# Selective-scan kernel: four buffers for the groups of states, weight preparation on GpSimd, and a group's turning one step sooner

## The chip, the cores and the metric

One core of one Trainium2 chip runs the whole program. The metric is the time of an execution on the device in microseconds. The profiles show one execution each.

## The reference, cut to what matters

Layer 0 is twelve blocks of a bidirectional selective scan over 1024 tokens of 256 channels, batch 8. Nearly all the time goes there. Layer 1, a wavelet block with attention, follows it once and is not touched.

```python
def _ssm(x, dbc_w, dtp_w, dtp_b, A_log, Dp):
    A = -jnp.exp(A_log)
    dbc = jnp.einsum('bld,ed->ble', x, dbc_w)
    delta, Bm, Cm = jnp.split(dbc, [DT_RANK, DT_RANK + D_STATE], axis=-1)
    delta = jax.nn.softplus(jnp.einsum('blr,dr->bld', delta, dtp_w) + dtp_b)
    dA = jnp.exp(delta[..., None] * A)
    dBu = delta[..., None] * Bm[:, :, None, :] * x[..., None]
    def step(h, inputs):
        dA_t, dBu_t, C_t = inputs
        h = dA_t * h + dBu_t
        y = jnp.einsum('bdn,bn->bd', h, C_t)
        return (h, y)
    ...
    return y + x * Dp

def _block(x, p):
    ...
    xn = (x - mu) / jnp.sqrt(var + LN_EPS) * ln_g + ln_b
    xp = jnp.einsum('bld,ed->ble', xn, pw) + pb
    z = jax.nn.silu(xp)
    xf = jax.nn.softplus(jnp.einsum('bld,ed->ble', xp, cfw) + cfb)
    x1 = _ssm(xf, dbcw, dtpw, dtpb, alog, dp)
    ...
    return x1 * z + x2 * z + skip
```

DIM is 256, D_STATE 16, DT_RANK 32, DEPTH 12.

## The kernel before, in words

Channels lie on the 128 partitions in two halves (`H2`), tokens in two chunks of 512 (`T`). One **item** is one layer of one batch element; there are 96. An item is 64 **steps**: 4 segments `q` (forward over chunk 0 and 1, backward over 1 and 0) times 16 states `n`. Four steps make a **group** `k`, so an item has 16 groups. Every engine runs its own list, written out step by step by `run`: two items unrolled, a loop over pairs of items, two items more. Semaphores tie the lists together.

In step `s`:

- GpSimd makes `du = u * B` for both halves (L790), up to three steps ahead of the scans, from rows `bB` that SyncE loads into a ring of four.
- ScalarE makes the decay factors `psA` in PSUM, one half at a time (`exp_dA`, L660); half `h` needs the scan of the step before to have read its half.
- VectorE scans each half (L845) into `hE`, four states of a group side by side.
- TensorE turns the states of a finished group, a quarter `w` of the group per step in two halves `v` (`turn_half`, L450), `TURN` = 5 steps after the quarter's own scan, into `psT`. ScalarE (26 of 32 halves) or VectorE copies it to `hT` in the next step (`copy_turned`, L617, L824; `COPY`), and a step later TensorE weighs it with the C rows `pick` into `psY` (`weigh`, L478; `WEIGH`). `CLOSE` and `START` are the steps in a segment where `psY` is copied out and where the D term is added through `diagD` (`add_d`, L497).

`hE` has three slots (`SLOTS`). Group number `at` of an item uses slot `at % 3`, but the last one uses slot 1, so that the next item starts with slot 0:

```python
def last_in_slot(at):
    return {0: -4, 1: -1, 2: -2, 15: 13}.get(at, at - 3)
```

A group's first scan waits until the last group in its slot is turned. Segments 1 and 3 go on from the end of segments 0 and 2. The slot may be taken by then, so ScalarE copies the last column of each group of segments 0 and 2 to `state` (`save_states`, L607), and the scans read it from there.

Between the steps lies the **dense** work of the items around: norm, projections, softplus, `u`, the way back. The table `AT` says in which step TensorE issues each, `DO` when the others work on it (t is the step, a half stands for its first half, 64 more is the next item). TensorE's results for it go through two banks `psD`, in the order of `USES`. Per item ScalarE also makes `expA` (L689), `negA` (L700), scales the rows of `w` by the gain of the norm (L712), and makes `diagD` (L694).

## Time and profile before

| | us |
|---|---|
| median of three runs | 19710.41 |
| lowest and highest | 19688.53 and 19712.8 |
| the profiled execution | 19717.4 |
| span of its trace | 19715.4 |

Engines in the profile: PE is TensorE (PEld its weight loads), DVE VectorE, ACT ScalarE, POOL GpSimd, SP SyncE. A time of an engine is the union of its instructions; instructions of one engine overlap by about a tenth of a microsecond, so what one occupies is read from the start of the next.

### The profile page before, as it was taken

What the parts mean: (1) busy time and instruction counts of PE and PEld (TensorE: products, weight loads), DVE (VectorE), ACT (ScalarE), POOL (GpSimd) and SP (SyncE); (2) the same over time, 40 slices, a digit from 0 to 9 for tenths busy, and PEclk for the clock granted to TensorE, in tenths of its full rate; (3) what the DMA queues carried; (4) which work ended last, traced back from release to release, by engine and by line L of the source; (5) the groups of instructions that cost most, each with busy time, mean ns of one, the idle gap of its engine ahead of it and who ended that gap; (6) DMA issues with size and microseconds to landing.
All of it is one profiled execution on the core that took longest, in us unless ns stands there. A gap on an engine that the chain in (4) does not pass through costs nothing. (4 is left out here: it accounts for less than half of the span.)

```text
span 19715.4 us, 402750 instructions
## 1 busy us (share of the span) xinstructions
PE 17165.9 (87%) x117033; PEld 9563.8 (49%) x117033; DVE 17194.0 (87%) x16357; ACT 17723.7 (90%) x30673; POOL 17111.3 (87%) x7300
## 2 busy tenths in 40 slices
PE   7888888888888888888888888888888888888886
PEld 4444444444444444444444444444444444444443
DVE  7888888888888888888888888888888888888897
ACT  7999999999999989999999989999899999999895
POOL 7888888888888888888888888888888988888894
PEclk9999999999999999999999999999999999999998
DMA  4444444444344433344343434444343444444443
GB/s 138 129 127 129 127 126 130 127 127 125 129 128 128 127 126 126 125 130 130 126 128 126 130 126 126 128 130 127 123 130 128 127 129 126 127 127 128 126 128 105
DMA packets 1502687, 2507.10 MB, mean 127 GB/s; under 512 B 345552, under 2 KB 345952, under 8 KB 1486688
## 3 DMA queue, kind: packets, MB, share of 16 engines
q1 hardware_dynamic: 1500128, 2477.15, 39.8%
q8 instruction: 1097, 17.97, 0.4%
q14 instruction: 1462, 11.98, 0.2%
HBM read 2337.97 MB, written 146.99 MB: 126 GB/s over the span
## 5 line engine op out<-in xcount | busy, mean ns | idle before, releaser
L790 POOL TENSOR_TENSOR du<-u,bB 128x1024 f32<-128x1024 f32 x6144 | 14446.8, 2382 | 1193.0 <-DVE hE L845 1185.0
L450 PE MATMUL psT<-const,hE 128*128 128x128 f32 x49152 | 8106.2, 296 | 1965.8 <-ACT hT L617 1372.7
L660 ACT ACTIVATE psA<-delta,negA 128x512 f32<-128x512 f32 x12288 | 8742.8, 713 | 875.8 <-DVE hE L845 713.0
L450 PEld LDWEIGHTS psT<-const,hE 128*128 128x128 f32 x49152 | 5642.6, 148 | 6529.7 <-ACT hT L617 3451.1
L845 DVE TENSOR_TENSOR_SCAN hE<-psA,du 128x512 f32<-128x512 f32 x6144 | 7162.4, 1210 | 1500.7 <-ACT psA L660 1100.0
L845 DVE TENSOR_TENSOR_SCAN hE<-psA,state,du 128x512 f32<-128x512 f32 x6144 | 7536.4, 1271 | 801.1 <-ACT psA L660 752.0
L617 ACT ACTIVATE hT<-psT 128x512 f32<-128x512 f32 x9984 | 6117.9, 613 | 452.9 <-PE psT L450 446.3
L478 PE MATMUL psY<-hT,pick 128*32 128x256 f32 x49152 | 4335.6, 426 | 192.7 <-ACT hT L617 174.1
L478 PEld LDWEIGHTS psY<-hT,pick 128*32 128x32 f32 x49152 | 1364.1, 150 | 2704.3 <-issue 1517.2
L567 PE MATMUL psD<-xp,w 128*128 128x512 f32 x3072 | 1693.3, 635 | 1.8 <-ACT xp L736 1.7
L824 DVE TENSOR_SCALAR hT<-psT 128x512 f32<-128x512 f32 x2304 | 1532.2, 665 | 60.3 <-PE psT L450 55.6
L805 POOL TENSOR_TENSOR delta<-delta,a_dt 128x1024 f32<-128x1024 f32 x384 | 912.4, 2376 | 716.6 <-ACT a_dt L752 707.4
L579 PE MATMUL psD<-rows,w 32*128 32x512 f32 x1536 | 1008.7, 740 | 227.7 <-DVE x_res L879 164.0
L558 PE MATMUL psD<-xc,w 128*128 128x512 f32 x1536 | 869.3, 651 | 3.2 <-DVE xc L865 2.7
L802 POOL TENSOR_TENSOR xf<-xf,a_conv 128x1024 f32<-128x1024 f32 x192 | 453.9, 2364 | 378.0 <-ACT a_conv L752 378.0
L681 ACT ACTIVATE delta<-psD,w 128x512 f32<-128x512 f32 x768 | 530.8, 691 | 89.7 <-PE psD L579 68.4
L682 ACT ACTIVATE a_conv<-psD,w 128x512 f32<-128x512 f32 x768 | 560.7, 730 | 0.0
L682 ACT ACTIVATE a_dt<-psD,w 128x512 f32<-128x512 f32 x768 | 533.9, 695 | 0.0
L567 PEld LDWEIGHTS psD<-xp,w 128*128 128x128 f32 x3072 | 496.1, 203 | 24.0 <-ACT xp L736 14.6
L802 POOL TENSOR_TENSOR xb<-xb,a_conv 128x1024 f32<-128x1024 f32 x192 | 458.1, 2386 | 44.3 <-ACT a_conv L752 44.3
L810 POOL TENSOR_TENSOR u<-delta,xf 128x1024 f32<-128x1024 f32 x192 | 456.6, 2378 | 15.5 <-POOL delta L805 15.2
L575 PE MATMUL psD<-xf,w 128*128 128x512 f32 x768 | 458.7, 685 | 6.1 <-POOL xf L802 6.1
(114 smaller groups left out, 11203.5 us busy)
## 6 DMA issues: line engine op xcount, KB each, us to landing
bB<-b_rows SPq DMA_DIRECT2D x6144, 256.0 KB, 3.5
pick<-c_rows SPq DMA_DIRECT2D x1536, 256.0 KB, 3.8
w<-w_in SPq DMA_DIRECT2D x96, 1047.0 KB, 4.9
xc<-x_layers SPq DMA_DIRECT2D x192, 512.0 KB, 4.2
x_res<-x_layers SPq DMA_DIRECT2D x192, 512.0 KB, 5.2
x_layers<-x_res SPq DMA_DIRECT2D x192, 512.0 KB, 5.2
b_rows<-rows SPq DMA_DIRECT2D x384, 32.0 KB, 3.1
c_rows<-spread SPq DMA_DIRECT2D x384, 32.0 KB, 3.1
```

The lines of the kernel that those rows point to most:

```text
L450: return pe.matmul(out, data, ident, start=start, stop=stop, is_transpose=True, skip_group_check=True)
L478: mm = pe.matmul(psY[b * STRIP:(b + 1) * STRIP, w, :], pick[:, k, :, 4 * w + b], hT[:, slot(4 * k + w), b // 2, b % 2, :], start=False, st ...
L567: mm = pe.matmul(out, w[par][:, at_w:at_w + P], xp[:, c, h, :], start=(h == 0), stop=(h == H2 - 1))
L579: mm = pe.matmul(out, w[par][96:P, W_DT + e * P:W_DT + (e + 1) * P], rows[96:P, :], start=True, stop=True)
L617: nc.scalar.activation(hT[:, slot(4 * k + w), v, :, :].rearrange("p b c -> p (b c)"), psT[:, v, :], ACT.Copy).then_inc(hT_act, 1)
L660: nc.scalar.activation(psA[:, h, :], delta[:, q % 2, h, :], ACT.Exp, scale=negA[par][:, h, n:n + 1]).then_inc(dA_ready, 1)
L682: nc.scalar.activation(size, psD[bank][:, :], ACT.Abs, bias=bias).then_inc(psd_free[bank], 1)
L790: nc.gpsimd.tensor_tensor(du[:, s % 4, :, :], u[:, q % 2, :, :], bB[:, ring, :].unsqueeze(1).broadcast_to([P, H2, T]), ALU.mult).then_inc( ...
L802: nc.gpsimd.tensor_tensor(xd, xd, a_conv[:, :, :], ALU.add).then_inc(sp_done, 1)
L805: nc.gpsimd.tensor_tensor(delta[:, q % 2, :, :], delta[:, q % 2, :, :], a_dt[:, :, :], ALU.add).then_inc(sp_done, 1)
L824: dve.tensor_scalar(hT[:, slot(4 * k + w), 1, :, :].rearrange("p b c -> p (b c)"), psT[:, 1, :], 1.0, None, ALU.mult).then_inc(hT_dve, 1)
L845: dve.tensor_tensor_scan(way(out[:, h, :]), way(psA[:, h, :]), way(du[:, s % 4, h, :]), initial, ALU.mult, ALU.add).then_inc(scan_done, 1)
```

## The change

- `TURN` is 4: TensorE begins with a group right behind its last scan. `COPY`, `WEIGH`, `CLOSE` and `START` follow.
- `hE` has one buffer for each group of a segment. A group's first scan waits for the turning of the same group of the segment before, and the scans of segments 1 and 3 read their start from `hE` itself. `state`, its copies and its semaphore are gone. `hT` keeps its three slots.
- `negA`, the scaling of `w` (one instruction of 128x512 for two of 128x256) and `diagD` (128x256 for two of 128x128) are done by GpSimd. `minus` holds -1.
- `AT` and `DO` have new numbers, most of them half a step or a step off.

```diff
--- before.py
+++ after.py
@@ -32,7 +32,7 @@
 GROUPS = 4
 BIG = GROUPS * SEGS
 DILATE = T + BLKS
-TURN = 5
+TURN = 4
 COPY = TURN + 1
 WEIGH = TURN + 2
 CLOSE = (TURN, TURN + 2)
@@ -54,23 +54,23 @@
-AT = {"bias0": 13, "bias1": 25, "mean0": 19, "var0": 25, "proj00": 31, "proj01": 32, "conv00": 36, "conv01": 37,
...
-      "log1": 45.5, "rstd1": 47.0, "norm1": 47.5, "bias0": 16.0, "bias1": 26.0, "neg0": 9.5, "neg1": 11.0,
-      "diag": 64.0, "silu": 77.0, "proj00": 31.5, "proj01": 33, "proj10": 52.5, "proj11": 53.5, "conv00": 38.5,
...
-      "exp_dt0": 53.0, "log_dt0": 54.5, "add_dt0": 58, "u0": 58, "rows0": 47, "perm0": 47.5, "conv10": 55.0,
...
+AT = {"bias0": 17, "bias1": 24, "mean0": 18, "var0": 25, "proj00": 30, "proj01": 32, "conv00": 35, "conv01": 37,
...
+      "log1": 45.0, "rstd1": 46.0, "norm1": 47.5, "bias0": 17.5, "bias1": 28.5, "neg0": 10.0, "neg1": 25, "diag": 59,
...
+      "log_dt0": 55.0, "add_dt0": 58, "u0": 58, "rows0": 47.0, "perm0": 48.5, "conv10": 56.0, "conv11": 57,
...
+      "back10": 121.5, "back11": 122.5, "new00": 137.5, "new01": 141.0, "new10": 123.5, "new11": 123.5, "gw": 28}
...
@@ -161,10 +161,10 @@
         spread = sb("spread", [2 * N, STRIP, BLKS])
         bB = sb("bB", [P, B_RING, T])
         du = sb("du", [P, 4, H2, T])
-        hE = sb("hE", [P, SLOTS, H2, T, 4])
+        hE = sb("hE", [P, GROUPS, H2, T, 4])
         hT = sb("hT", [P, SLOTS, 2, 2, C])
         pick = sb("pick", [P, GROUPS, STRIP, BLKS])
-        state = sb("state", [P, GROUPS, H2, 4])
+        minus = sb("minus", [P, 1])
         y_save = sb("y_save", [P, TB, C])
         y_out = sb("y_out", [P, TB, C])
 
@@ -208,7 +208,6 @@
         hT_act = sem("hT_act")
         hT_dve = sem("hT_dve")
         weighed = sem("weighed")
-        state_saved = sem("state_saved")
         y_saved = sem("y_saved")
         y_copied = sem("y_copied")
 
@@ -295,15 +294,6 @@
         def last_in_slot(at):
 
             return {0: -4, 1: -1, 2: -2, 15: 13}.get(at, at - 3)
-
-        def slot_of(q, k):
-
-            return slot(GROUPS * q + k)
-
-        def same_slot(i, q, k):
-
-            last = last_in_slot(GROUPS * q + k)
-            return (i, *divmod(last, GROUPS)) if last >= 0 else (i - 1, *divmod(last + BIG, GROUPS))
 
         def pairs_before(i, q, k, w):
 
@@ -462,7 +452,7 @@
                 for b in range(2):
                     at = (4 * w + 2 * v + b) * STRIP
                     for h in range(H2):
-                        states = hE[:, slot_of(q, k), h, at:at + STRIP, :]
+                        states = hE[:, k, h, at:at + STRIP, :]
                         mm = turn(psT[:, v, b * C + h * P:b * C + (h + 1) * P],
                                   states.rearrange("p t n -> p (t n)"), start=True, stop=True)
                 mm.then_inc(turned, 1)
@@ -595,18 +585,11 @@
                     follow(ITEMS, 0, 0, s, lambda part: None)
 
             pe.wait_ge(const_loaded, 16)
-            pe.wait_ge(ones_set, 2)
+            pe.wait_ge(ones_set, 3)
             run(pe, step, dense, tail)
 
         @block.scalar
         def _(act):
-            def save_states(i, q, k):
-
-                end = T - 1 if q == 0 else 0
-                wait(act, scan_done, 2 * (i * STEPS + N * q + 4 * k + 4))
-                nc.scalar.activation(state[:, k, :, :], hE[:, slot_of(q, k), :, end, :],
-                                     ACT.Copy).then_inc(state_saved, 1)
-
             def copy_turned(i, q, k, w, v):
 
                 if on_vector(k, w, v) or not exists(i):
@@ -646,10 +629,6 @@
                 others(0)
                 exp_dA(par, q, m, 1, g)
                 copy_turned(*now, 1)
-                if m % 4 == 1:
-                    _, qp, kp, _ = place(i, q, m, 5)
-                    if qp % 2 == 0:
-                        save_states(i, qp, kp)
                 for half in range(2):
                     if m == CLOSE[half]:
                         close(i, q, half)
@@ -687,17 +666,6 @@
                     wait(act, w_loaded[par], loads(j, par, 16))
                     wait(act, prep_done, j)
                     nc.scalar.activation(expA[:, :], w[par][:, W_A:W_A + H2 * N], ACT.Exp).then_inc(expA_done, 1)
-                if t == DO["diag"]:
-                    wait(act, d_done, 2 * SEGS * j)
-                    wait(act, w_loaded[par], loads(j, par, 16))
-                    for h in range(H2):
-                        a = nc.scalar.activation(diagD[:, h, :], ident, ACT.Copy,
-                                                 scale=w[par][:, W_D + h:W_D + h + 1])
-                    a.then_inc(diag_done, 1)
-                if t == DO["neg1"]:
-                    wait(act, expA_done, j + 1)
-                    wait(act, dA_ready, 2 * (j - 1) * STEPS)
-                    nc.scalar.activation(negA[par][:, :, :], expA[:, :], ACT.Copy, scale=-1.0).then_inc(prep_done, 1)
                 for e in range(H2):
                     if t == DO[f"bias{e}"]:
                         bank = bank_of(j, par, f"bias{e}")
@@ -706,12 +674,6 @@
                         wait_freed(act, j - 1, 1 - par, "proj11")
                         nc.scalar.activation(pbias[:, e:e + 1], psD[bank][:, 0:1], ACT.Identity,
                                              bias=w[par][:, W_PB + e:W_PB + e + 1]).then_inc(psd_free[bank], 1)
-                        if e == 1:
-                            for h in range(H2):
-                                rows_w = w[par][:, W_PROJ + h * C:W_PROJ + (h + 1) * C]
-                                a = nc.scalar.activation(rows_w, rows_w, ACT.Copy,
-                                                         scale=w[par][:, W_G + h:W_G + h + 1])
-                            a.then_inc(gw_done, 1)
                 for c in range(2):
                     if t == DO[f"square{c}"]:
                         wait_freed(act, j, par, f"mean{c}")
@@ -795,6 +757,23 @@
             def dense(j, par, t, part):
                 if part == 0:
                     return
+                if t == DO["neg1"]:
+                    wait(pool, expA_done, j + 1)
+                    wait(pool, dA_ready, 2 * (j - 1) * STEPS)
+                    nc.gpsimd.tensor_tensor(negA[par][:, :, :].rearrange("p h n -> p (h n)"), expA[:, :],
+                                            minus[:, :].broadcast_to([P, H2 * N]), ALU.mult).then_inc(prep_done, 1)
+                if t == DO["gw"]:
+                    wait_use(pool, j, "bias1")
+                    rows_w = w[par][:, W_PROJ:W_PROJ + H2 * C].rearrange("p (h c) -> p h c", h=H2)
+                    nc.gpsimd.tensor_tensor(rows_w, rows_w,
+                                            w[par][:, W_G:W_G + H2].unsqueeze(2).broadcast_to([P, H2, C]),
+                                            ALU.mult).then_inc(gw_done, 1)
+                if t == DO["diag"]:
+                    wait(pool, d_done, 2 * SEGS * j)
+                    wait(pool, w_loaded[par], loads(j, par, 16))
+                    nc.gpsimd.tensor_tensor(diagD[:, :, :], ident.unsqueeze(1).broadcast_to([P, H2, P]),
+                                            w[par][:, W_D:W_D + H2].unsqueeze(2).broadcast_to([P, H2, P]),
+                                            ALU.mult).then_inc(diag_done, 1)
                 for q in range(SEGS):
                     xd = xf[:, q, :, :] if q < 2 else xb[:, q - 2, :, :]
                     if t == DO[f"add_conv{q}"]:
@@ -810,6 +789,8 @@
                         nc.gpsimd.tensor_tensor(u[:, q % 2, :, :], delta[:, q % 2, :, :], xd,
                                                 ALU.mult).then_inc(u_done, 1)
 
+            pool.wait_ge(ones_set, 3)
+            pool.wait_ge(const_loaded, 16)
             run(pool, step, dense, lambda s: None)
 
         @block.vector
@@ -831,17 +812,14 @@
                 wait(dve, du_done, g + 1)
                 if isinstance(i, int) and i == 0 and s == 0:
                     dve.wait_ge(zeros_stored, 16 * SEGS)
-                ip, qp, kp = same_slot(i, q, m // 4)
+                k = m // 4
                 if m % 4 == 0:
-                    wait(dve, turned, 8 * groups_before(ip, qp, kp) + 8)
-                if m % 4 == 0 and qp % 2 == 0:
-                    wait(dve, state_saved, (ip * 2 + qp // 2) * GROUPS + kp + 1)
-                elif m % 4 == 0 and q % 2:
-                    wait(dve, state_saved, (i * 2 + q // 2) * GROUPS + m // 4 + 1)
-                out = hE[:, slot_of(q, m // 4), :, :, m % 4]
+                    wait(dve, turned, 8 * groups_before(*before(i, q), k) + 8)
+                end = T - 1 if q == 1 else 0
+                out = hE[:, k, :, :, m % 4]
                 for h in range(H2):
                     wait(dve, dA_ready, 2 * g + 1 + h)
-                    initial = state[:, m // 4, h, m % 4:m % 4 + 1] if q % 2 else 0.0
+                    initial = hE[:, k, h, end, m % 4:m % 4 + 1] if q % 2 else 0.0
                     dve.tensor_tensor_scan(way(out[:, h, :]), way(psA[:, h, :]), way(du[:, s % 4, h, :]),
                                            initial, ALU.mult, ALU.add).then_inc(scan_done, 1)
                     if h == 0:
@@ -894,6 +872,7 @@
 
             dve.memset(ones[:, :], 1.0 / C).then_inc(ones_set, 1)
             dve.memset(eps[:, :], 1e-5).then_inc(ones_set, 1)
+            dve.memset(minus[:, :], -1.0).then_inc(ones_set, 1)
             dve.memset(hE[:, 0, :, :, :], 0.0).then_inc(zeros_set, 1)
             run(dve, step, dense, tail)
```

On ScalarE, in item 1 at steps 25 to 27 of the list before: `pbias` is the projection's bias, `psA` the decay factors, `hT` a copy of turned states.

```order
466 L617 ACTIVATE hT<-psT 128x512
467 L752 ACTIVATE a_conv<-a_conv 128x1024
468 L660 ACTIVATE psA<-delta,negA 128x512
469 L617 ACTIVATE hT<-psT 128x512
470 L707 ACTIVATE pbias<-psD,w 128x1
471 L712 ACTIVATE w<-w 128x256 x2
472 L660 ACTIVATE psA<-delta,negA 128x512
473 L617 ACTIVATE hT<-psT 128x512
```

The same place after. The `log` of the variance (L684) comes ahead of `pbias` now.

```order
445 L639 ACTIVATE psA<-delta,negA 128x512
446 L684 ACTIVATE psD<-psD,eps 128x512
447 L639 ACTIVATE psA<-delta,negA 128x512
448 L600 ACTIVATE hT<-psT 128x512
449 L675 ACTIVATE pbias<-psD,w 128x1
450 L689 ACTIVATE psD<-psD 128x512
451 L639 ACTIVATE psA<-delta,negA 128x512
452 L600 ACTIVATE hT<-psT 128x512
```

The two rows on `w` are gone from it, and `pbias` stands with the next operation on the variance.

On GpSimd, in item 1, steps 24 to 28, with the waits, before:

```order
115 L805 TENSOR_TENSOR delta<-delta,a_dt 128x1024 [waits sp_ready]
116 L790 TENSOR_TENSOR du<-u,bB 128x1024 [waits scan_done,b_loaded1]
117 L810 TENSOR_TENSOR u<-delta,xb 128x1024 [waits du_done,sp_done]
118 L790 TENSOR_TENSOR du<-u,bB 128x1024 [waits scan_done,b_loaded2]
119 L790 TENSOR_TENSOR du<-u,bB 128x1024 [waits scan_done,b_loaded3]
120 L790 TENSOR_TENSOR du<-u,bB 128x1024 [waits scan_done,b_loaded0]
121 L802 TENSOR_TENSOR xb<-xb,a_conv 128x1024 [waits sp_ready]
122 L790 TENSOR_TENSOR du<-u,bB 128x1024 [waits scan_done,b_loaded1]
```

and after:

```order
121 L784 TENSOR_TENSOR delta<-delta,a_dt 128x1024 [waits sp_ready]
122 L752 TENSOR_TENSOR du<-u,bB 128x1024 [waits scan_done,b_loaded1]
123 L763 TENSOR_TENSOR negA<-expA,minus 128x32 [waits dA_ready,expA_done]
124 L752 TENSOR_TENSOR du<-u,bB 128x1024 [waits scan_done,b_loaded2]
125 L752 TENSOR_TENSOR du<-u,bB 128x1024 [waits scan_done,b_loaded3]
126 L789 TENSOR_TENSOR u<-delta,xb 128x1024 [waits du_done,sp_done]
127 L752 TENSOR_TENSOR du<-u,bB 128x1024 [waits scan_done,b_loaded0]
128 L781 TENSOR_TENSOR xb<-xb,a_conv 128x1024 [waits sp_ready]
129 L768 TENSOR_TENSOR w<-w 128x512 [waits psd_ready]
130 L752 TENSOR_TENSOR du<-u,bB 128x1024 [waits scan_done,b_loaded1]
```

The rows on `negA` and `w` are new; `u` stands a product later, and `w` waits for a matmul of TensorE that reads the unscaled rows.

On VectorE, in item 1, around steps 48 and 49, with the waits, before:

```order
126 L845 SCALAR_TENSOR_TENSOR hE<-psA,du 128x512 [waits dA_ready]
127 L845 SCALAR_TENSOR_TENSOR hE<-psA,state,du 128x512 [waits state_saved,dA_ready,turned,du_done]
128 L865 TENSOR_TENSOR xc<-xc,psD 128x1024 [waits sq_done,rstd_done]
129 L887 TENSOR_SCALAR spread<-psD 32x16x32 [waits rows_stored,rows_set]
130 L845 SCALAR_TENSOR_TENSOR hE<-psA,state,du 128x512 [waits dA_ready]
131 L845 SCALAR_TENSOR_TENSOR hE<-psA,state,du 128x512 [waits dA_ready,du_done]
132 L824 TENSOR_SCALAR hT<-psT 128x512 [waits weighed,turned]
```

and after:

```order
128 L823 SCALAR_TENSOR_TENSOR hE<-psA,hE,du 128x512 [waits dA_ready,turned,du_done]
129 L805 TENSOR_SCALAR hT<-psT 128x512 [waits weighed,turned]
130 L843 TENSOR_TENSOR xc<-xc,psD 128x1024 [waits sq_done,rstd_done]
131 L823 SCALAR_TENSOR_TENSOR hE<-psA,hE,du 128x512 [waits dA_ready]
132 L823 SCALAR_TENSOR_TENSOR hE<-psA,hE,du 128x512 [waits dA_ready,du_done]
133 L865 TENSOR_SCALAR spread<-psD 32x16x32 [waits rows_stored,rows_set]
134 L823 SCALAR_TENSOR_TENSOR hE<-psA,hE,du 128x512 [waits dA_ready]
135 L823 SCALAR_TENSOR_TENSOR hE<-psA,hE,du 128x512 [waits dA_ready,du_done]
```

`state_saved` is gone from the first scan, the copy to `hT` stands in step 48, and `spread` has moved from between the scans of step 48 to between those of step 49.

## Rows read from the trace of the kernel before

**Rows 1.** The page: span, and busy time of each engine (share of the span).

```profile
span 19715.4 us, 402750 instructions
...
PE 17165.9 (87%) x117033; PEld 9563.8 (49%) x117033; DVE 17194.0 (87%) x16357; ACT 17723.7 (90%) x30673; POOL 17111.3 (87%) x7300
```

**Rows 2.** Busy us (instructions) of PE, PEld, DVE, ACT, POOL; TensorE clock, DMA share, GB/s.

```profile
5000.00:6000.00 1000.00, 880.49 (x6014) 489.83 (x6014) 876.98 (x830) 909.62 (x1574) 881.19 (x377) 0.93 0.40 127
10000.00:10013.00 13.00, 10.22 (x73) 5.40 (x72) 9.91 (x10) 12.52 (x22) 9.76 (x5) 1.00 0.66 220
```

**Rows 3.** The activation that makes `z`, all instances: durations, first and last start.

```profile
L763 ACT ACTIVATE z<-xp x96: 1910/1911/1914, 134.1 to 19335.8; 128x2048 f32<-128x2048 f32 x96
```

**Rows 4.** Who waited for whom: us in total, times, longest.

```profile
DVE hE L845 <- ACT psA L660: 1852.1, 2197, 21.1
...
ACT psA L660 <- DVE hE L845: 713.0, 1132, 2.1
...
ACT hT L617 <- PE psT L450: 446.3, 482, 2.6
...
DVE hE L845 <- PE psT L450: 305.7, 279, 4.3
...
DVE hE L845 <- POOL du L790: 114.7, 100, 1.4
```

**Rows 5.** Groups by line: busy us, mean ns, idle before and releaser.

```profile
L790 POOL TENSOR_TENSOR du<-u,bB 128x1024 f32<-128x1024 f32 x6144 | 14446.8, 2382 | 1193.0 <-DVE hE L845 1185.0 <-DMA bB<-b_rows 3.4
...
L858 DVE TENSOR_TENSOR xc<-xc,psD 128x1024 f32<-128x1024 f32 x192 | 229.5, 1195 | 49.9 <-PE psD L546 49.9
...
L700 ACT ACTIVATE negA<-expA 128x32 f32<-128x32 f32 x96 | 27.2, 284 | 0.0
```

**Rows 6.** ScalarE in order of time, three places: start, us, instruction.

```profile
10025.04 0.24 ACT L607 ACTIVATE state<-hE 128x8 f32<-128x8 f32 x1
10025.13 1.09 ACT L752 ACTIVATE a_conv<-a_conv 128x1024 f32<-128x1024 f32 x1
...
10078.04 1.00 ACT L712 ACTIVATE w<-w 128x256 f32<-128x256 f32 x2
10078.84 0.78 ACT L660 ACTIVATE psA<-delta,negA 128x512 f32<-128x512 f32 x1
...
10198.44 0.69 ACT L694 ACTIVATE diagD<-const,w 128x128 f32<-128x128 f32 x2
```

**Rows 7.** Scans that waited for a slot, and ScalarE behind the last.

```profile
10009.81 3.45 DVE L845 TENSOR_TENSOR_SCAN hE<-psA,du 128x512 f32<-128x512 f32 x3 [2.30 <-PE psT L450]
...
10130.51 3.45 DVE L845 TENSOR_TENSOR_SCAN hE<-psA,du 128x512 f32<-128x512 f32 x3 [0.40 <-PE psT L450]
...
10182.48 3.63 DVE L845 TENSOR_TENSOR_SCAN hE<-psA,state,du 128x512 f32<-128x512 f32 x3 [0.24 <-PE psT L450]
...
10183.80 0.69 ACT L660 ACTIVATE psA<-delta,negA 128x512 f32<-128x512 f32 x1 [1.22 <-DVE hE L845]
```

**Rows 8.** All engines around step 48, in order of time.

```profile
10139.52 1.21 DVE L845 TENSOR_TENSOR_SCAN hE<-psA,du 128x512 f32<-128x512 f32 x1
...
10140.84 0.66 PE L450 MATMUL psT<-const,hE 128*128 128x128 f32 x4
...
10141.83 1.19 DVE L865 TENSOR_TENSOR xc<-xc,psD 128x1024 f32<-128x1024 f32 x1
...
10142.94 1.00 DVE L887 TENSOR_SCALAR spread<-psD 32x512 f32<-32x512 f32 x1
...
10145.08 0.69 ACT L660 ACTIVATE psA<-delta,negA 128x512 f32<-128x512 f32 x1 [1.93 <-DVE hE L845]
```

**Rows 9.** GpSimd from step 28, and around the addition at step 61.

```profile
10079.40 14.02 POOL L790 TENSOR_TENSOR du<-u,bB 128x1024 f32<-128x1024 f32 x6
10093.92 2.38 POOL L790 TENSOR_TENSOR du<-u,bB 128x1024 f32<-128x1024 f32 x1 [0.50 <-DVE hE L845]
...
10182.66 2.35 POOL L802 TENSOR_TENSOR xf<-xf,a_conv 128x1024 f32<-128x1024 f32 x1 [3.28 <-ACT a_conv L752]
```

More of the change, by code:

```diff
@@ L54 @@
 W_COLS = W_A + H2 * N
-AT = {"bias0": 13, "bias1": 25, "mean0": 19, "var0": 25, "proj00": 31, "proj01": 32, "conv00": 36, "conv01": 37,
[3 rows of a table removed]
+AT = {"bias0": 17, "bias1": 24, "mean0": 18, "var0": 25, "proj00": 30, "proj01": 32, "conv00": 35, "conv01": 37,
[3 rows of a table added]
       "back00": 137, "back01": 138}
-DO = {"center0": 22.0, "square0": 23.0, "log0": 28.5, "rstd0": 29.0, "norm0": 29.5, "center1": 39.5, "square1": 41.5,
[11 rows of a table removed]
+DO = {"center0": 21.0, "square0": 23.5, "log0": 28.0, "rstd0": 28.5, "norm0": 29.0, "center1": 40.0, "square1": 41.5,
[11 rows of a table added]
 USES = sorted(AT, key=lambda name: (AT[name] % STEPS, -(AT[name] // STEPS)))
```

22 rows, old and new, of tables (AT, DO) are left out of this document.

## The prediction

> **What bounds the kernel now.** First the page's busy row: four engines are busy between 87% and 90% of a span of 19715.4 us, ScalarE most [rows 1]. No engine is full, so the time is made by one of them at a time, with handovers. Second, the length of one item: `z` is written once per item, 96 times, the first at 134.1 and the last at 19335.8, so an item takes (19335.8 - 134.1) / 95 = 202.1 us, and 96 of them are nearly the whole kernel [rows 3]. In a stretch in the middle ScalarE works 909.6 of 1000 us, which is 183.8 us of an item, with 18.3 us idle; the other three are near 177 to 178 [rows 2].
>
> Third, the waits, divided by 96 [rows 4]. VectorE's scans wait 19.3 us per item for the decay factors `psA` that ScalarE makes, while ScalarE waits 7.4 us for scans (713.0) and 4.6 us for TensorE's turned states `psT`. So the commonest case is: ScalarE is late, VectorE stands. What shortens ScalarE's list shortens the item wherever ScalarE is not itself waiting soon after. The scans also wait 3.2 us per item for TensorE to finish turning the group whose `hE` slot they want.
>
> **State copies gone.** Eight per item. One lasts 0.24 us, but ScalarE overlaps its instructions: the operation behind it starts 0.09 us after it (10025.04 to 10025.13) [rows 6]. So each is worth 0.1 us, 0.8 in all.
>
> **Weight preparation leaves ScalarE.** By starts again: the two scalings of `w` 0.80 us (10078.04 to 10078.84), the two `diagD`, lasting 0.69 together, 0.59 without the overlap of 0.1 with what follows [rows 6]; `negA` lasts 284 ns [rows 5] and by the same overlap costs about 0.12. Together 1.5 us. With the copies ScalarE's list is 2.3 us per item shorter. All of `w` and `diagD` lies where VectorE is waiting for ScalarE or ScalarE runs without a gap; the state copies and `negA` lie partly just ahead of a wait of ScalarE, and there they only lengthen the wait. I count 0.8 + 0.6 from the first, half of 0.9 from the second: 1.9 us; ends 0 and 2.3.
>
> **The same work on GpSimd.** No GpSimd operation of these shapes is in the trace. The nearest row is `du`, 1024 columns, 2382 ns [rows 5]. By columns, 512 of `w` cost 1.19 us, 256 of `diagD` 0.6, 32 of `negA` 0.07: 1.9 us. If the cost were fixed per instruction it would be 3 x 2.38 = 7.1. I take 1.9, since the same engine's operations at 1024 columns all agree and nothing shows a fixed part. It lands on an engine with 24 us idle per item. Behind `w` (step 28, right behind the addition to `xb` that ends at 10079.4) six products run without a gap and then GpSimd waits 0.50 us for the scans again, being as far ahead as its ring lets it [rows 9]; behind `diagD` (step 59) it waits 3.28 us for `a_conv` two steps later anyway [rows 9]. So 0 on the path; with no cover, 1.9 per item. What is queued behind is `du`, and for that the scans would wait. The PE's `proj00` waits for the scaled `w`, two steps (6 us) later.
>
> The Trainium skill ("GPSIMD Engine Reference", 4.1 Engine selection) says that two-input elementwise work does not belong on GpSimd, about half as fast as VectorE. The rows agree on the ratio: 2382 ns against 1195 for 1024 columns [rows 5]. By that rule the move swaps 1.5 us of ScalarE for 1.9 us and loses 0.4 us per item, 38 us in all, if both engines were on the path; the idle time in [rows 9] is why I don't follow it. [...]
>
> **Four group buffers.** With three slots, the group at steps 60 to 63 and the second group of an item take a slot used only two groups before, so their first scan waits until the last turn, which runs in the same step. The 279 waits are about three per item [rows 4]: 2.30, 0.40 and 0.24 us in this item [rows 7]. Four slots put four groups (16 steps) between, and the last turn is then 9 steps old; this wait goes to zero. Its worth is another matter. Under the 2.30 ScalarE is busy 12.52 of 13.00 us [rows 2]: VectorE, let go earlier, would meet `psA` unmade. Behind the 0.24 ScalarE waits 1.22 for the scan [rows 7], so there it counts, and the 0.40 likewise. I take 0.6 us per item; ends 0 and 3.2.
>
> **Turning one step sooner.** TensorE's first turn of a group now needs the scan that ended one step back instead of two. In the trace of before, TensorE's turn in such a step starts 0.11 us behind that scan: it ended at 10139.52 + 1.21 = 10140.73, the turn began at 10140.84 [rows 8]. The turn waits there for ScalarE's copy that follows the same scans, so the new wait is met just before the old one: 0. It is thin, though. The copies, the weighing and the additions through `diagD` move with it; no operation is added. The chain is a step (3 us) shorter, once, at the end. The loads of `pick` on SyncE's queue find their buffer free one step earlier, and the row loads behind them lose nothing.
>
> **The tables.** Most entries move by half a step or one. One move has a visible price: before, `xc` (10141.83 to 10142.94: 1.11 us) and `spread` (1.00 long, 0.9 without the overlap) both stand between the two scans of step 48, and ScalarE then waits 1.93 us [rows 8]. After, `spread` stands one step later, between other scans, so each delay is half as long and ScalarE has its own work to cover it. I take half: 0.9 us (ends 0 and 1.9). The rest I take at 0; I can't price each from the trace.
>
> **Sum.** 1.9 + 0.6 + 0.9 = 3.4 us per item, 96 x 3.4 = 326, and 3 at the end. The profiled execution took 19717.4: 19717 - 329 = 19388. The median of the runs is 7 lower, so 19380, 1.7% faster.
>
> **Rivals.** (A) All stalls pay: the freed time is handed round, so that 2.3 + 3.2 + 1.9 = 7.4 us per item go, 710 in all: 19000. For it: ScalarE's 18 us idle are half handovers that shift when anything does. Against: the 12.52 of 13.00.
> (B) The relief is off the path: ScalarE waits longer for scans and `psT`, since TensorE and VectorE keep their lists at 177 us plus handovers. TensorE's turns wait for ScalarE's copies, and those for the turns, a circle that nothing in the change shortens. Then 0 to 0.4 us per item: 19690.
> (C) Slower: the thin margin of the turn. 16 first turns per item now wait for the scan in front. If the scans come later relative to TensorE than now, each wait delays the turn, the copy on ScalarE and every exponential behind that copy. It decides from 3.4 / 16 = 0.21 us per group; half a half-turn's 0.66, 0.33 us, makes 5.3 us, net +1.9 per item: 19890. For it: 0.11 us. Against: the copy and the exponential behind it leave about a microsecond before the next scan needs them.
> (D) GpSimd becomes late: 1.9 us (or up to 7.1) per item reach the scans. At 1.9 it eats half of the gain: 19560. It takes a lead of GpSimd below its extra 1.2 us at step 28, and there it was at the end of its ring four operations later.
>
> **Chances.** Forecast with its own range 19200 to 19600, including (D): 0.66. (A) 0.12, (B) 0.08, (C) 0.14. Within 0.2% (39 us) is about what a measurement of this kernel can't tell from no change. So faster 0.78, same 0.08, slower 0.14. The range takes (A) and most of (B) in: 19000 to 19690.
>
> **What would show it.** Right: scans waiting for TensorE's `psT` near zero instead of 305.7 us; ScalarE's busy time down by about 200 us; the scans' wait for `psA` down from 1852; ScalarE's waits for scans about equal or less. GpSimd's three operations near 1.2, 0.6 and 0.1 us; scans waiting for `du` still near the 114.7 us of now [rows 4]. A row "TensorE waits for scan" of more than some 300 us would speak for (C), scans waiting for `du` over 300 us for (D). The prediction is wrong if the item stays at 202 us, with the time that ScalarE is spared returning as idle time in front of `psA` and `hT`.

## The result, and the profile after

The changed kernel takes 19772.49 us in the median of seven runs (19757.24 to 19782.31), beside 19710.41 for the kernel before in the same session: ratio 1.0034, 95% interval 1.0022 to 1.0046. It is slower by 0.34%; the forecast was 19380 and faster.

The page of the changed kernel, span and busy times, against [rows 1]:

```profile
span 19780.5 us, 400685 instructions
...
PE 16902.8 (85%) x117033; PEld 9483.9 (48%) x117033; DVE 17180.7 (87%) x16358; ACT 17567.9 (89%) x29425; POOL 17285.1 (87%) x7588
```

ScalarE was relieved of 156 us (17723.7 before), and the span grew by 65. The view of `z`, against [rows 3], gives (19399.2 - 139.4) / 95 = 202.7 us per item, 0.6 more than before:

```profile
L725 ACT ACTIVATE z<-xp x96: 1912/1915/1923, 139.4 to 19399.2; 128x2048 f32<-128x2048 f32 x96
```

The waits of the changed kernel, against [rows 4] (total us, times, longest):

```profile
DVE hE L823 <- ACT psA L639: 2341.7, 2732, 21.0
...
ACT psA L639 <- DVE hE L823: 1035.1, 1985, 1.8
...
ACT hT L600 <- PE psT L440: 318.3, 519, 2.6
...
DVE hE L823 <- POOL du L752: 43.4, 98, 1.4
...
PEld psT L440 <- DVE hE L823: 17.1, 33, 1.3
```

The scans' wait for a slot (305.7 before) is gone: there is no such row. But **both** waits of the handshake over `psA` grew: VectorE for ScalarE by 490 us, ScalarE for VectorE by 322. The two engines stand for one another by turns. TensorE waits for a scan 17.1 us in all. The third term of the forecast's sum, `spread` out of the way of `xc`, brought nothing. VectorE, then ScalarE, around step 48 of an item, the place of [rows 8]:

```profile
10384.90 1.28 DVE L823 TENSOR_TENSOR_SCAN hE<-psA,hE,du 128x512 f32<-128x512 f32 x1
10386.10 0.66 DVE L805 TENSOR_SCALAR hT<-psT 128x512 f32<-128x512 f32 x1
10386.68 1.21 DVE L843 TENSOR_TENSOR xc<-xc,psD 128x1024 f32<-128x1024 f32 x1
10387.81 2.45 DVE L823 TENSOR_TENSOR_SCAN hE<-psA,hE,du 128x512 f32<-128x512 f32 x2
```

```profile
10389.12 0.69 ACT L639 ACTIVATE psA<-delta,negA 128x512 f32<-128x512 f32 x1 [1.70 <-DVE hE L823]
```

`spread` has left the gap between the two scans, but a copy `hT` of VectorE has taken its place beside `xc`: 0.58 us (10386.10 to 10386.68) for 0.9. ScalarE still waits 1.70 us, for 1.93. That copy stood one step later before. It was moved by `TURN`, and the forecast hadn't looked at it. Nor did the move of `spread` bring anything where the copies kept their steps, as the account at the end shows.

### The profile page after: what moved, and what is told of

Read it like the earlier page. It is cut to its first block and busy times, and to the rows that moved or that the text cites. A ratio compares the mean times of both kernels' runs of the same rounds, so it can differ in the third digit from the quotient of the medians.

```text
span 19780.5 us, 400685 instructions
## 1 busy us (share of the span) xinstructions
PE 16902.8 (85%) x117033; PEld 9483.9 (48%) x117033; DVE 17180.7 (87%) x16358; ACT 17567.9 (89%) x29425; POOL 17285.1 (87%) x7588
## 5 line engine op out<-in xcount | busy, mean ns | idle before, releaser
L440 PE MATMUL psT<-const,hE 128*128 128x128 f32 x49152 | 7990.9, 294 | 2169.9 <-ACT hT L600 1574.1
L639 ACT ACTIVATE psA<-delta,negA 128x512 f32<-128x512 f32 x12288 | 8706.5, 712 | 1211.9 <-DVE hE L823 1035.1
L440 PEld LDWEIGHTS psT<-const,hE 128*128 128x128 f32 x49152 | 5564.5, 146 | 6632.0 <-ACT hT L600 3828.5
L823 DVE TENSOR_TENSOR_SCAN hE<-psA,hE,du 128x512 f32<-128x512 f32 x6144 | 7531.3, 1269 | 706.0 <-ACT psA L639 680.8
L600 ACT ACTIVATE hT<-psT 128x512 f32<-128x512 f32 x9984 | 6085.0, 610 | 442.1 <-PE psT L440 318.3
L557 PE MATMUL psD<-xp,w 128*128 128x512 f32 x3072 | 1587.7, 599 | 1.7 <-ACT xp L698 1.7
L548 PE MATMUL psD<-xc,w 128*128 128x512 f32 x1536 | 805.4, 608 | 3.2 <-DVE xc L843 2.8
L536 PE MATMUL psD<-xc,ones 128*128 128x512 f32 x768 | 473.0, 703 | 198.0 <-ACT a_conv L661 166.1
```

Of the source, the lines that this page charges most:

```text
L440: return pe.matmul(out, data, ident, start=start, stop=stop, is_transpose=True, skip_group_check=True)
L557: mm = pe.matmul(out, w[par][:, at_w:at_w + P], xp[:, c, h, :], start=(h == 0), stop=(h == H2 - 1))
L600: nc.scalar.activation(hT[:, slot(4 * k + w), v, :, :].rearrange("p b c -> p (b c)"), psT[:, v, :], ACT.Copy).then_inc(hT_act, 1)
L639: nc.scalar.activation(psA[:, h, :], delta[:, q % 2, h, :], ACT.Exp, scale=negA[par][:, h, n:n + 1]).then_inc(dA_ready, 1)
L823: dve.tensor_tensor_scan(way(out[:, h, :]), way(psA[:, h, :]), way(du[:, s % 4, h, :]), initial, ALU.mult, ALU.add).then_inc(scan_done, 1)
```

## The experiments

First come the four parts of the change, alone and taken back one at a time; then the question that they raised, in which steps VectorE's copies stand. Every kernel was timed beside the kernel before, which took 19702 to 19713 us in the four sessions, and all kernels compute the whole reference. "Kernel before" or "changed kernel" says what an edit starts from.

**Each part by itself, from the kernel before.** Four group buffers, no `state` and no copies of it:

```diff
-        hE = sb("hE", [P, SLOTS, H2, T, 4])
+        hE = sb("hE", [P, GROUPS, H2, T, 4])
```

> The kernel before with four group buffers alone: no state copies on ScalarE, scans of segments 1 and 3 start from hE, old tables, TURN 5, weight preparation on ScalarE. Theory T (the structure gains, the new tables lose it again): scans' waits for psT 305.7 to near 0, ScalarE 0.8 us per item shorter, time 60 to 200 us below before. Theory H (time spared on one engine comes back as handover, wherever it is spared): waits for psT go to 0 and the scans' waits for psA rise by as much, time within 40 us of before. Theory C (the late turn of TURN 4 costs): faster too, as nothing is turned sooner here.

19611.93 us, ratio 0.9952 (0.9938 to 0.9966): 90 us, 0.9 per item. The slot waits fell from 305.7 to 37.2 us and 77 us of state copies (0.8 per item by the forecast's count) went too, so about two thirds of the stall, or more, came back as other waits. Theory T's range holds.

`negA`, the scaling of `w` and `diagD` on GpSimd as in the change (at steps 25, 28 and 59):

```diff
-                            for h in range(H2):
-                                ...
-                                a = nc.scalar.activation(rows_w, rows_w, ACT.Copy, ...
+                if t == DO["gw"]:
+                    nc.gpsimd.tensor_tensor(rows_w, rows_w, ...
```

> The kernel before with the weight preparation on GpSimd alone, in the steps of the changed kernel (negA 25, w 28, diagD 59); all else, tables and TURN too, as before. Theory T: 1.5 us per item off ScalarE counts, time 80 to 150 us below before. Theory H: within 40 us. GpSimd late: above before, with scans waiting for du over 200 us instead of 114.7.

19653.44 us, 0.9975 (0.9966 to 0.9984): 48 us, 0.5 per item, where 1.5 us of ScalarE's list had gone. That is between the ranges of the two theories.

`TURN` alone:

```diff
-TURN = 5
+TURN = 4
```

> The kernel before with TURN 4 alone. Theory C: VectorE's copies to hT move from steps 1 and 3 of a group to 0 and 2 and meet other dense work, and TensorE's first turn waits for the scan in front: 100 to 500 us above before. Theory T: within 60 us, since the rows of before had the turn begin behind the scan anyway.

20290.55 us, 1.0297 (1.0283 to 1.0311). This is the big one: the edit that the forecast priced at zero costs 589 us by itself, more than theory C's range. The waits of its profiled execution (20350.86 us, 60 above the median):

```profile
DVE hE L845 <- ACT psA L660: 2739.6, 2929, 21.1
...
ACT psA L660 <- DVE hE L845: 1166.9, 1939, 2.5
...
DVE hE L845 <- PE psT L450: 16.5, 37, 2.0
```

The same two rows grew as in the changed kernel, more strongly, and the scans' wait for a slot fell to 16.5 us, as the last turn of a group comes a step earlier. So `TURN` does what it says, and loses elsewhere.

The new `AT` and `DO` alone:

```diff
-AT = {"bias0": 13, "bias1": 25, "mean0": 19, ...
+AT = {"bias0": 17, "bias1": 24, "mean0": 18, ...
```

> The kernel before with the new numbers of AT and DO alone (the entry gw unused: ScalarE scales w right behind bias1, at 28.5). Theory T: 150 to 500 us above before. Theory H and theory C: within 60 us.

19974.11 us, 1.0140 (1.0124 to 1.0155). Here the scans' wait for a slot doubled:

```profile
DVE hE L845 <- PE psT L450: 622.0, 191, 4.0
```

**Is it the turning, or the copies that come with it?** `COPY` is `TURN + 1`, and VectorE does the second half of quarter 3, and of quarter 1 of even groups. With `TURN` 5 these copies fall in the second and fourth step of every four (steps 1 and 3 modulo 4), with `TURN` 4 in the first and third. The other quarters can be given to VectorE so that its copies keep their steps at `TURN` 4:

```diff
-    return v == 1 and (w == 3 or w == 1 and k % 2 == 0)
+    return v == 1 and (w == 0 or w == 2 and k % 2 == 0)
```

> TURN 4 alone, three slots, old tables, but VectorE takes other halves of psT, so that its copies stand in the same steps as before the change (steps 1 and 3 of a group instead of 0 and 2) and ScalarE's lighter steps too. Theory P (phase: the table of dense work is laid around the steps in which VectorE copies, and TURN moves these steps): most of the 3% of TURN 4 alone is gone, time within 150 us of before. Theory L (lag: TensorE, ScalarE and VectorE are coupled one step closer, wherever the copies stand): it stays 400 us or more above before.

19741.49 us, 1.0013 (1.0004 to 1.0022): of the 589 us about 550 are back, as theory P has it. Turning early costs nearly nothing here; what costs is the step in which VectorE copies.

**The changed kernel taken back in parts.** With `TURN` 5:

> The changed kernel with TURN 5 again: four buffers, preparation on GpSimd, new tables. If the new tables are made for TURN 4 (they cost 1.4% with TURN 5 and three slots): near 19700 + 275 - 140, 19780 to 19900, no better than the changed kernel's 19772. If the new tables are good for the new structure: below 19600.

19419.72 us, 0.9850 (0.9836 to 0.9863). With `TURN` 4 and the tables of before:

> The changed kernel with the old tables (only negA 25, w 28 and diagD 59 as in the change): TURN 4, four buffers, preparation on GpSimd. If the parts add up: before + 2.97% - 0.48% - 0.25%, near 20140; so the new tables are worth 370 us at TURN 4. If TURN 4 costs through the three slots: under 19800.

20127.02 us, 1.0208 (1.0194 to 1.0221), as the sum of the parts has it. With both of before, so that buffers and GpSimd's work are left:

> Before with four buffers and preparation on GpSimd, TURN 5 and the old tables. If the two add up: -0.48% - 0.25%, near 19560, better than both kernels. Theory H (spared time comes back as handover): near 19610, no better than the buffers alone.

19642.70 us, 0.9962 (0.9949 to 0.9976). The two don't add: beside four buffers GpSimd's work gains nothing (19611.93 without it, in another session; the intervals overlap). `TURN` 4 costs 484 us between these last two kernels. The three give the account of the change in its own surroundings, from 19713: buffers and GpSimd -70, new tables -223, `TURN` +353 (the last across two sessions; by the ratios 363). The first two lead to 19420, close to the 19380 that was forecast for all, but by luck: the first gained 170 us less than its forecast (2.5 us per item), the second 137 more (0.9).

**The same edit in the changed kernel**, VectorE's copies in their old steps:

> The changed kernel, TURN 4 kept, with VectorE taking other halves of psT so that its copies stand in steps 1 and 3 of a group, as in the kernel before. Phase theory: the 1.8% by which the changed kernel lies above its own version with TURN 5 (19420) are the steps of VectorE's copies, so 19380 to 19480. Rival (the closer coupling of TURN 4 costs): it stays above 19650.

19604.73 us, 0.9949 (0.9936 to 0.9963): 168 of the 353 us return, between the two theories. For the rest the traces show a second mover: `CLOSE` is made from `TURN` too, and ScalarE's copy of `psY` (medians of 594 to 659 ns in the traces of this kernel and of the one with `TURN` 5) went from steps 5 and 7 of a segment to 4 and 6. ScalarE has such work in three segments of four, so in six steps of an item (4, 6, 20, 22, 52, 54). In all six its list, taken as below, is 0.5 to 0.6 us longer in this kernel than with `TURN` 5, and in five of them it was the longer list already. That lengthens the sum of the longer lists by 2.9 us per item; 1.9 us are measured. No run moves `CLOSE` alone, so its share is argued, not shown. In the kernel before the same move, with the copies in their old steps, came with 29 us.

**The other way round:** buffers as in the first experiment, `TURN` 5, but VectorE's copies put into the steps where `TURN` 4 has them:

```diff
-    return v == 1 and (w == 3 or w == 1 and k % 2 == 0)
+    return v == 1 and (w == 2 or w == 0 and k % 2 == 0)
```

> The kernel with four buffers alone (TURN 5, old tables, 19612) with VectorE's copies moved to steps 0 and 2 of a group, where TURN 4 puts them, and nothing else. Phase theory: it loses what TURN 4 loses, 400 to 600 us: 20000 to 20200. Rival (coupling): within 100 us of 19612.

20390.71 us, 1.0344 (1.0330 to 1.0358): 779 us over the first experiment (19611.93), more than forecast, with no operation added and no turn moved. One place shows why. VectorE with the copies in their old steps, by start and length: the scans of step 16 and the first of step 17, a copy, the next scans:

```profile
10203.66 3.63 DVE L820 TENSOR_TENSOR_SCAN hE<-psA,hE,du 128x512 f32<-128x512 f32 x3
10207.21 0.67 DVE L802 TENSOR_SCALAR hT<-psT 128x512 f32<-128x512 f32 x1
10207.80 3.62 DVE L820 TENSOR_TENSOR_SCAN hE<-psA,hE,du 128x512 f32<-128x512 f32 x3
```

No waits. And with the copy a step earlier, between the scans of step 16; VectorE to the first scan of step 18, and then ScalarE in step 17:

```profile
10598.71 1.28 DVE L820 TENSOR_TENSOR_SCAN hE<-psA,hE,du 128x512 f32<-128x512 f32 x1 [0.78 <-ACT psA L638]
10599.91 0.67 DVE L802 TENSOR_SCALAR hT<-psT 128x512 f32<-128x512 f32 x1
10600.49 3.64 DVE L820 TENSOR_TENSOR_SCAN hE<-psA,hE,du 128x512 f32<-128x512 f32 x3
10604.78 1.28 DVE L820 TENSOR_TENSOR_SCAN hE<-psA,hE,du 128x512 f32<-128x512 f32 x1 [0.66 <-ACT psA L638]
```

```profile
10601.80 0.69 ACT L638 ACTIVATE psA<-delta,negA 128x512 f32<-128x512 f32 x1 [0.57 <-DVE hE L820]
10602.43 0.58 ACT L599 ACTIVATE hT<-psT 128x512 f32<-128x512 f32 x1
```

VectorE copies in the step in which ScalarE has little (ScalarE waits 0.57 us for it), and in the next, where ScalarE has much and now one copy more, VectorE waits 0.66.

**The theory: a step lasts as long as the longer list.** `psA` has one buffer for each half. The exponential of step s+1 waits for the scan of the same half in step s, and each scan for its exponential; neither engine can be a step ahead. So a step costs the longer of two lists: ScalarE's from exponential to exponential, and VectorE's from scan to scan, each by its starts with the waits taken off. Both lists can be taken from the traces for each of the 64 steps, as means over items 4 to 91, and the longer ones summed. In us, for steps 16 and 17 of the last two kernels:

```
                                  step 16        step 17       sum of the
                               ACT    DVE     ACT    DVE      longer lists
copies in their old steps      2.32   2.37    2.94   2.95        5.32
copies a step earlier          1.97   2.97    3.46   2.44        6.43
```

The pair lasts 5.32 and 6.07 us in the two traces (a part of a step's lead carries over). And over all 64 steps, beside what an item of the profiled execution took:

```
us per item                                   longer lists   measured
kernel before                                        199.6      202.4
first experiment (buffers)                           198.8      201.1
  ... copies moved                                   209.4      209.3
GpSimd's work alone                                  198.2      201.4
TURN 4 alone                                         208.5      208.8
  ... copies in their old steps                      200.0      203.4
changed kernel                                       202.9      203.0
  ... TURN 5                                         199.6      199.3
  ... tables of before                               207.0      206.7
  ... tables of before, TURN 5                       197.4      201.8
  ... copies in their old steps                      202.5      201.2
new tables alone                                     200.5      204.9
  ... and four buffers                               200.3      199.6
  ... and GpSimd's work                              199.9      204.7
```

(The profiled executions of `TURN` 4 alone, and of it with the copies in their old steps, lie 0.6 and 0.8 us per item above their medians.)

The sum is no bound (a lead of part of a step can be carried over), and it leaves out every wait but that for `psA`. The tables alone stall 6.5 us per item for slots. From the kernel before to the changed one it rises by 3.3 us and the item by 0.6, as the 3.2 us of slot waits are gone. For the edits to `TURN` and to the copies in this table it has the sign each time, and the size between a quarter and twice: 8.9 us for the 6.4 of `TURN` alone, 10.6 for 8.2 with the copies moved, 9.6 for 4.9 with the tables of before, 3.3 for 3.7 with the new ones, 0.4 for 1.8 with the copies put back in the changed kernel. For the new tables beside four buffers it has the wrong sign (197.4 to 199.6, where the item goes from 201.8 to 199.3): their gain lies in waits outside the lists. These rows were worked out after their runs; the kernels below that place the copies anew were forecast by the theory.

**Why the parts don't add.** The new tables with four buffers, without GpSimd's work and with `TURN` 5:

> New tables and four buffers, TURN 5, preparation on ScalarE (w scaled at 28.5). If the 1.4% that the new tables cost alone are stalls for slots (psT waits 622 us with them): near 19500. If they come from the late scaling of w on ScalarE: above 19800.

19462.84 us, 0.9877 (0.9861 to 0.9892). And with GpSimd's work but three slots:

> New tables and preparation on GpSimd, TURN 5, three slots with state copies. If the tables' loss is stalls for slots: still near 19850, with psT waits near 600 us. If it is the late scaling of w on ScalarE: below 19650.

19938.92 us, 1.0115 (1.0100 to 1.0131), scans waiting 567.8 us for slots. Both come out as stalls for slots, and not as the late scaling of `w`. So the buffers are worth 90 us with the tables of before and 511 with the new ones (19974 to 19463). The new tables lose with three slots and gain with four.

**Using it.** If the list decides, VectorE's 24 copies of an item belong in steps in which ScalarE has much and VectorE little. In the changed kernel:

```diff
+ON_STEPS = [3, 4, 6, 8, 9, 14, 15, 17, 19, 22, 24, 25, 33, 36, 37, 39, 41, 42, 50, 52, 54, 55, 56, 57]
+def on_vector(q, k, w, v):
+    return v == 1 and (N * q + 4 * k + w + COPY) % STEPS in ON_STEPS
```

> The changed kernel (TURN 4) with the same number of copies on VectorE, 24 of 128 per item, but in the steps 3, 4, 6, 8, 9, 14, 15, 17, 19, 22, 24, 25, 33, 36, 37, 39, 41, 42, 50, 52, 54 to 57, chosen so that the sum over the steps of the longer list (ScalarE's between its exponentials, VectorE's between scans) is least: 191.4 us per item where the changed kernel has 202.9. Theory M (a step costs the longer list): 193 to 197 us per item, 18800 to 19200. Rival (the turns and their circle with the copies bind): no better than 19500.

18803.92 us, 0.9545 (0.9532 to 0.9558), at the lower end of theory M's range. It is 4.9% faster than the changed kernel by the same instructions, 24 halves changing places, and the fastest of all kernels here. Its page, a stretch of 1000 us against [rows 2], and the two waits:

```profile
PE 16562.8 (88%) x117033; PEld 9401.6 (50%) x117033; DVE 17136.1 (91%) x16358; ACT 17468.7 (93%) x29425; POOL 17267.0 (92%) x7588
```

```profile
5000.00:6000.00 1000.00, 887.90 (x6304) 505.28 (x6304) 914.24 (x868) 939.30 (x1583) 928.05 (x409) 0.95 0.44 134
```

```profile
DVE hE L828 <- ACT psA L644: 1135.2, 1698, 21.1
...
ACT psA L644 <- DVE hE L828: 338.7, 742, 1.4
```

Busy times are those of the changed kernel within 0.6% on ScalarE and VectorE, 2% on TensorE; 1207 us of waiting for `psA` went on VectorE and 696 on ScalarE. The longer lists sum to 190.3 us, measured 192.7. The same places with `TURN` 5:

> The same with TURN 5, the copies in the same steps. Theory M: within 60 us of the one with TURN 4, since TURN in itself costs nothing. If TURN 4 has a price of its own: 100 us or more below it.

18860.74 us, 0.9571 (0.9558 to 0.9584): with the copies in the same steps, `TURN` 4 is the faster by 57 us, within theory M's 60 (longer lists 190.6 us, measured 193.4).

**The opposite end:** no copy on VectorE (`return False`), with `TURN` 4 and with 5:

> The changed kernel (TURN 4) with all copies of psT on ScalarE, none on VectorE. Theory M: the sum of the longer lists is 201.0 us per item against 202.9, so although ScalarE has 11.5 us more per item the time is not above the changed kernel's 19772: 19550 to 19800. If ScalarE's busy time sets the time: 20500 or more.

> The same with TURN 5. Theory M: within 60 us of the one with TURN 4 (sums 200.0 and 201.0 us, which differ by the copies out of psY and the table). If TURN 4 has a price of its own: 100 us or more below it.

19535.58 us, 0.9916 (0.9903 to 0.9930), and 19618.44 us, 0.9957 (0.9944 to 0.9971). The first page:

```profile
PE 16612.3 (85%) x117033; PEld 9349.1 (48%) x117033; DVE 15908.6 (82%) x14054; ACT 18484.0 (95%) x31729; POOL 17282.1 (89%) x7588
```

ScalarE, the busiest engine, is given 916 us more, and the kernel is 237 us faster than the changed one. No reading by the busiest engine explains that. The list does: where ScalarE is nearly always the late one, no step is lengthened by VectorE's copy (ScalarE waits for scans 227.8 us, for 1035.1). The longer lists of the two sum to 199.7 and 199.1 us, measured 200.1 and 201.3. The first kernel is 14 us below theory M's range. The second misses: `TURN` 4 is again faster, by 83 us where 60 were the limit, and the lists have the sign wrong. What turning early gains in these two pairs no run shows.

## Why the prediction was wrong, step by step

- **"Turning one step sooner: 0" is the step that failed.** In the changed kernel's surroundings it costs 353 us, 3.7 per item, and alone 589. The forecast costed what `TURN` makes TensorE wait for, and there it was right: the turns wait 17.1 us for scans. It wrote that the copies "move with it; no operation is added" and stopped. What it left out: six copies of VectorE per segment go to the step before. VectorE has 0.58 us more in the step that each enters, and ScalarE, which copies both halves in the step that it leaves, about 0.5 us more there. With `TURN` 4 alone VectorE has the longer list in 20 of the 24 steps entered, ScalarE in 22 of the 24 left (9 and 13 in the kernel before). Moving 0.58 and 0.5 us so in the lists of the kernel before lengthens their sum by 10.5 us, an estimate from its trace that has the sign and is above the 6.4 measured. The moved `CLOSE` seems to add to it.
- **The frame, "ScalarE is late, VectorE stands"**, was an average. 19.3 and 7.4 us of waiting per item in [rows 4] stood side by side, and the second is no leftover: it comes from the steps in which VectorE's list is the longer. Relief of ScalarE pays in the others.
- **ScalarE's relief and the buffers: 2.5 us per item forecast, 0.7 measured** (70 us). Alone, buffers with the state copies gone gave 0.9 and GpSimd's work 0.5; together less than their sum. GpSimd's work counted 0.5 with the new tables as well (19462.84 to 19419.72, across two sessions). Beside four buffers and the tables of before it gained nothing though the longer lists fell by 1.4 us, and a stall at the end of the loop grew: step 63 took 4.2 us more than its longer list, for 2.3 with the buffers alone. Its rows stand below.
- **The tables: 0.9 forecast, 2.3 measured** beside the new buffers and `TURN` 5. The one place that was priced gave nothing, in the changed kernel and in those with `TURN` 5 too: steps 48 and 49 take 7.27 us together in the kernel before and 7.29 with the new tables alone. `spread` lengthens VectorE's list of step 49 (2.95 to 3.81 us) by what it takes off that of step 48 (4.32 to 3.48), and VectorE has the longer list in both, so nearly nothing of the delay was hidden. The gain came from places priced at 0. From the tables of before to the new ones, with all else of the change and `TURN` 5, the time beyond the longer list falls from 2.1 to 0.3 us in step 51, from 1.6 to 0.6 in step 39, and from 4.2 to 2.5 in steps 63 and 0 together. That last part is the stall at the end of the loop shown below, so up to 1.7 of the 2.3 us may be no merit of the tables. Beside the buffers alone they gain 1.6 (19611.93 to 19462.84).
- **GpSimd was right.** Its three operations last 1.05, 0.62 and 0.25 us for 1.2, 0.6 and 0.07 forecast, and scans waiting for `du` fell from 114.7 to 43.4 us. The fall isn't the move's: they wait 115.0 us with the move alone, 51.4 with `TURN` 4 alone, and 219.0 in the changed kernel with `TURN` 5 (217.1 there without the move). (D) is out. The Trainium skill ("GPSIMD Engine Reference", 4.1 Engine selection) puts two-input elementwise work on VectorE, as GpSimd takes about twice as long. No run here tests that choice, since the work came from ScalarE. The loss of 38 us that the forecast drew from it, for the case that both engines are on the path, didn't come: the move gained 48 us alone.
- **The slot waits went** as forecast, and the 2.30 us one was, as argued, mostly hidden.
- **(C) had the sign and neither the mechanism nor the size.** Its mark, TensorE waiting over 300 us for scans, isn't there. (A) and (B) ended at a gain or at no change for the whole, and it was neither.
- **The stated sign of failure came true**: the item at 202 us, the spared time back in front of `psA`. But most of that wait is the price of `TURN`: it is 1789.8 us with `TURN` 5 and 2341.7 with 4. In front of `hT` it did not return (446.3 to 318.3).

One gap between the theory and the times can be traced in part. In the changed kernel with the tables of before and `TURN` 5 the longer lists sum to 197.4 us and 201.8 are measured. The trace shows where most of the 4.4 us lie: 4.2 in step 63, 2.1 in step 51 (ScalarE waits there for `psT`), 1.6 in step 39 (scans wait for `du`), less what is made good elsewhere. The last two were there before (1.7 and 1.6), and step 63 had 2.2. Step 63 of every second item ends a turn of the loop over pairs. ScalarE there, in this kernel and in the kernel before:

```profile
8147.94 0.69 ACT L639 ACTIVATE psA<-delta,negA 128x512 f32<-128x512 f32 x1 [6.80 <-issue]
```

```profile
8178.73 0.69 ACT L660 ACTIVATE psA<-delta,negA 128x512 f32<-128x512 f32 x1 [3.01 <-issue]
```

The profile names nothing that ScalarE waits for in these gaps. The median of this gap over the loop is 6.6 us in this kernel, 3.2 in the kernel before, 3.4 with the buffers alone, and 2.0 to 3.7 in the others; in some of those, the changed kernel among them, a second gap of 2.5 to 2.9 us often follows one instruction later.

What stays open: what these gaps are, and why the first is twice as long in this kernel; how much of the 353 us is `CLOSE`; and what `TURN` 4 gains where the copies stand in the same steps.

## What to carry to other kernels

When two engines hand work over through a single buffer, cost an edit as the sum over steps of the longer of the two lists, not by either engine's busy time. It gave the direction of the large edits here, and the rough size; it is blind to waits outside the two lists, so look for those in the trace as well. A lag constant is not only a dependency: list every operation whose step is made from it, on every engine, and look at what already stands in the step where it lands. Work that either of two engines can do (here the copies) is best placed step by step, after the other work is fixed: that was worth 4.9% with the same operations, and a table that was fitted for one lag or number of buffers has to be fitted again for another.

## What the runs showed of the hardware

The three operations that GpSimd took over, with a broadcast second input:

```profile
L768 POOL TENSOR_TENSOR w<-w 128x512 f32<-128x512 f32 x96 | 101.0, 1053 | 36.8 <-PE psD L531 36.8
...
L774 POOL TENSOR_TENSOR diagD<-const,w 128x256 f32<-128x256 f32 x96 | 59.6, 621 | 0.0
...
L763 POOL TENSOR_TENSOR negA<-expA,minus 128x32 f32<-128x32 f32 x96 | 23.6, 245 | 6.7 <-ACT expA L668 6.7
```

512, 256 and 32 columns took 1053, 621 and 245 ns: 1.69 ns per column and a fixed part near 0.19 us, so less per column than the 2.33 of `du` and some fixed cost; the forecast had taken none.

TensorE's mean granted clock differed between kernels of the same work: 0.931 of full before, 0.944 after, 0.929 to 0.931 with `TURN` 4 alone (0.925 in its profiled execution, the longest), 0.954 to 0.956 in the fastest, and 0.958 with no copy on VectorE. It doesn't order the times: the last two stand at nearly the same clock and 3.9% apart, and the changed kernel is slower than the kernel before at the higher clock.
